# Stacked K and q with their slots interleaved: rows of a slot on every sixth partition, three rows of ones instead of a padded block

## The chip, the cores and the metric

The program runs on one core of one Trainium2 chip. The metric is the device time in microseconds, shown as the median of three runs. The core has five engines with instruction streams of their own: TensorE (PE, whose weight loads the profile lists as PEld), VectorE (DVE), ScalarE (ACT), GpSimd (POOL) and SyncE (SP). In this kernel every DMA is issued by SP, in one order, and the 16 DMA engines of the core carry them.

## The reference, cut to what matters

For 32 sequences (`B`) of 56 query tokens and 1500 context tokens with width 128, the reference computes `x + cross_attention(layernorm(x), ctx)` and then a second layer (self-attention and a mixture of eight experts) on the result. Only the first part is touched by the change:

```python
q = relu(queries @ Wq + bq); k = relu(keys @ Wk + bk); v = relu(values @ Wv + bv)   # 16 heads of 8
scores = einsum('bhqd,bhkd->bhqk', q, k) / sqrt(8)
attn = softmax(scores, axis=-1)
y = einsum('bhqk,bhkd->bhqd', attn, v)
x = x + relu(y @ Wo + bo)
```

Everything is float32 in the reference.

## The kernel before, in words

**Stacked operands.** The scores are made with bf16 matmuls that are as good as float32. A float32 number is cut into three bf16 parts, and a product of two such numbers is the sum of six part products, the "slots" (`K_PART = [0, 0, 0, 1, 1, 2]` says which part of K stands in a slot, `Q_PART` which part of q). A head has 8 numbers, and two heads (`h2`) are taken together, so a slot has 16 rows and the six slots have `ROWS = 96` rows, all contracted in one matmul. The 16 heads are 8 pairs (`g`, or `pair`).

- `kp` holds the three parts of K for a chunk of 500 context tokens, on 128 partitions (16 heads x 8 numbers), three buffers.
- `k_stack[128, 6, 8, 500]` is the stacked K, a ring of `PERIOD = 6` chunks. For each chunk SP issues six DMAs (L256), one per slot: each copies the 128 partitions x 500 of a part into 16 partitions x 8 x 500 of the stack. Before the change slot `s` is written to partitions `16*s` to `16*s+15`.
- `q_stack` holds the stacked q of all 32 sequences. It is made by `stack_q` (L282) once: 12 small DMAs for the first two sequences (`B_FIRST = 2`), then 12 larger ones for the other 30 (`q_stack<-qp`, 210 KB each, three at a time between the first K copies). Each writes 8 partitions.
- `q_max` and `q_turn` are the q of the sequence at work, copied out of `q_stack` by POOL (L347, L350).

**Two passes over the scores.** For a chunk `n` PE first makes the scores in one orientation (`max_scores`, L683: 8 matmuls of 96 rows x 500 columns), from which DVE takes the maximum per query (L443). When the three chunks of a sequence are done, the negated maxima, cut into three bf16 parts, are turned into rows by PE and put by ACT into `q_turn[96:99]` (L405), and the second orientation (`scores`, L666: 32 matmuls of 125 x 112 per chunk) adds them because the K side has rows of ones there. Before the change the whole block of partitions 96 to 127 (`SHIFT:128`) of `k_stack` is ones, `q_turn[99:128]` is zero, and the matmul contracts all 128 rows. ACT takes the exponential (L373) and PE multiplies with the values (`pv`, L699).

**The order of the work.** It is written out by hand: `steps` (L208) runs a step per chunk, six of them as a loop body, with the numbers `i` and `k` for chunk `6*i + k`. At a step with chunk `n`, the second scores are those of `n`, the maxima those of `n + 4`, the values (L725) those of `n + 5` and the keys (L715) those of `n + 6`. So the five steps ahead of chunk 0, `step(-1, 1)` to `step(-1, 5)`, only fill the pipeline. SP has its own order (L239): at a step it issues, where they are due, three of the large `q_stack` copies, the load of context chunk `n + 6` (`cT<-in_ctx`, 250 KB), the copy of the block of ones to the next ring place (L250, five times in all), and the six K copies of chunk `n + 5`, which wait for POOL to finish the cut of that chunk (`kcut_ready`, L254). PE's first `scores` waits for all five copies of the ones (`ones_spread`, L658).

**A chunk's way.** `cT` lands, PE makes keys (L715), ACT rectifies them twice (L393, L397), POOL cuts them in three instructions (L337, L338, L341), SP issues the six K copies (L256), they land, PE runs `max_scores` (L683).

Of the kernel before, what the change touches and what calls it, by code (L numbers as in the profile page):

```python
# [18 lines left out]
U32 = mybir.dt.uint32  # L19
# [8 lines left out]
PQ = 2 * SQ  # L28
CH = 500
TK = 125  # L30
# [3 lines left out]
PERIOD = 2 * CPB  # L34
# [5 lines left out]
NSLOT = len(K_PART)  # L40
ROWS = 16 * NSLOT
SHIFT = ROWS
SCALE = DK ** -0.5
TWO_ONES = 0x3F803F80
EPS_LN, EPS_RMS = 1e-5, 1e-6
# [16 lines left out]
def wait(eng, sem, value):  # L62

    if not isinstance(value, int) or value > 0:
        eng.wait_ge(sem, value)


def there(n, count=NCH):

    return not isinstance(n, int) or 0 <= n < count  # L70
# [16 lines left out]
def cross_attention(nc, ins, t):  # L87
# [8 lines left out]
    with ExitStack() as ctx:  # L96
# [6 lines left out]
        def sem(name):  # L103
            return ctx.enter_context(nc.semaphore(name))
# [49 lines left out]
        pool = sem("pool_chain")  # L154
        ident = sem("ident_ready")
        ones_ready = sem("ones_ready")
# [47 lines left out]
        def at(i, k):  # L204

            return i * PERIOD + k

        def steps(eng, step):  # L208

            for k in range(1, PERIOD):
                step(-1, k)
            for k in range(PERIOD):
                step(0, k)
            with eng.Fori(1, NCH // PERIOD - 1) as i:
                for k in range(PERIOD):
                    step(i, k)
            for k in range(PERIOD):  # L220
                step(NCH // PERIOD - 1, k)
# [3 lines left out]
        @block.sync  # L225
        def _(sp):
            def load_ctx(i, k):
                n = at(i, k)
                if there(n):
                    if isinstance(n, int):  # L230
                        src = ins["ctx"][n]
                    else:
                        src = ins["ctx"][bass.ds(sp.snap(n), 1)].rearrange("o d s -> (o d) s")
                    if isinstance(n, int) and n < 3:
                        return
                    wait(sp, vals_done, n - 2)
                    sp.dma_start(cT[:, k % 3, :], src).then_inc(ctx_loaded[k % 3], 16)

            def step(i, k):  # L239
                if isinstance(i, int) and i < 0 and k >= 2:  # L240
                    sp.wait_ge(q_zero, 3)
                    sp.wait_ge(q_ready, G)
                    sp.wait_ge(q_cut, G)
                    for j in range(3 * (k - 2), 3 * (k - 1)):
                        stack_q(j // 2, j % 2, slice(B_FIRST, B), q_rest_stacked)
                load_ctx(i, k + 6)
                n = at(i, k + 5)
                if isinstance(n, int) and 1 <= n < PERIOD:
                    sp.wait_ge(ones_ready, 1)
                    sp.dma_start(t.k_stack[SHIFT:128, n, :, :], t.k_stack[SHIFT:128, 0, :, :])\  # L250
                        .then_inc(ones_spread, 16)
                if there(n):
                    wait(sp, scores_done, 2 * NT * (n - 5))
                    sp.wait_ge(kcut_ready, n + 1)  # L254
                    for s in range(NSLOT):
                        sp.dma_start(t.k_stack[16 * s:16 * s + 16, (k + 5) % PERIOD, :, :],  # L256
                                     kp[:, (k + 5) % 3, K_PART[s], :]).then_inc(stack_loaded[(k + 5) % PERIOD], 16)


            x_rows = ins["x"].rearrange("(n par) q d -> par q n d", par=2)  # L260

            def load_x(pairs, done):
                for par in range(2):
                    sp.dma_start(t.x[64 * par:64 * par + SQ, pairs, :], x_rows[par][:, pairs, :]).then_inc(done, 16)
                    sp.dma_start(t.x[64 * par + SQ:64 * par + 64, pairs, :], x_rows[par][0:64 - SQ, pairs, :])\
                        .then_inc(done, 16)

            load_x(slice(0, 4), x_first)
            for dst, src in ((wq[:, :], ins["Wq"]), (bq[:, :], ins["bq"]), (t.wk[:, :], ins["Wk"]),
                             (t.bk[:, :], ins["bk"])):  # L270
                sp.dma_start(dst, src).then_inc(wqk_in, 16)
            load_x(slice(4, PAIRS), x_in)
            for n in range(3):
                sp.dma_start(cT[:, n, :], ins["ctx"][n]).then_inc(ctx_loaded[n], 16)
            for dst, src in ((t.wv[:, :], ins["Wv"]), (t.wo[:, :], ins["Wo"]),
                             (bv_col[:, :], ins["bv"].rearrange("a d -> d a")),
                             (t.neg_bv[:, :], ins["bv"].partition_broadcast(128)),
                             (bo_row[:, :], ins["bo"].partition_broadcast(128))):
                sp.dma_start(dst, src).then_inc(w_in, 16)
            sp.wait_ge(q_zero, 1)  # L280

            def stack_q(s, h2, batches, done):  # L282
                r = 16 * s + 8 * h2
                sp.dma_start(t.q_stack[r:r + 8, :, h2, batches, :].rearrange("p g b q -> p g (b q)"),
                             qp[64 * h2:64 * h2 + 64, Q_PART[s], batches, :].rearrange("p b q -> p (b q)"))\
                    .then_inc(done, 16)

            sp.wait_ge(q_ready, 1)
            sp.wait_ge(q_cut, 1)
            for s in range(NSLOT):  # L290
                for h2 in range(2):
                    stack_q(s, h2, slice(0, B_FIRST), q_stacked)
            step(-1, 0)
            steps(sp, step)

            for dst, src in ((t.g1[:, :], ins["g1"]), (t.g2[:, :], ins["g2"]), (t.ff_wq[:, :], ins["fWq"]),
                             (t.wvc[:, :], ins["Wvc"]), (t.ff_wo[:, :], ins["fWo"]), (t.wr[:, :], ins["Wr"]),
                             (t.ebias[:, :], ins["eb"].partition_broadcast(128))):
                sp.dma_start(dst, src).then_inc(ff_in, 16)
            for h in range(FH):  # L300
                sp.dma_start(t.wkc[:, h, :], ins["Wkc"]).then_inc(ff_in, 16)
            sp.wait_ge(w_in, 16 * 5)
            sp.wait_ge(ff_in, 16 * 11)

        @block.gpsimd
        def _(g):
# [6 lines left out]
                .then_inc(q_zero, 1)  # L313
            g.wait_ge(q_zero, 1)

            g.memset(t.k_stack[SHIFT:128, 0, :, :].bitcast(U32), TWO_ONES).then_inc(ones_ready, 1)
            g.wait_ge(ones_ready, 1)
            for c in range(2):
                z = t.q_stack[:, 4 * c:4 * c + 4, :, B_FIRST:B, :].rearrange("p g h b q -> p (g h) (b q)")
                g.memset(z.bitcast(U32), 0).then_inc(q_zero, 1)  # L320
                g.wait_ge(q_zero, 2 + c)
            g.memset(t.q_turn[SHIFT:128, :, :], 0.0).then_inc(pool, 1)
            g.wait_ge(pool, 2)

            def step(i, k):
                b = 2 * i + (k + 6) // 3
# [38 lines left out]
        def _(a):  # L365
            def exp(i, k, tile, half):
                n = at(i, k)
                if there(n):
                    j = 2 * NT * k + 2 * tile + half
                    a.wait_ge(scores_done, 2 * NT * n + 2 * tile + half + 1)  # L370
                    if half == 0:
                        wait(a, pv_done, NT * n + tile - 2)
                    a.activation(probs[0:TK, (NT * k + tile) % 3, HALF * half:HALF * (half + 1)],  # L373
                                 s_bank[j % 3][0:TK, 0:HALF], ACT.Exp, scale=SCALE).then_inc(probs_ready, 1)

# [7 lines left out]
            def step(i, k):  # L383
# [18 lines left out]
                if k % 3 == 2 and there(b, B):  # L402
                    for half, bank in enumerate((bank_a, bank_b)):
                        a.wait_ge(mrow_done, 2 * b + half + 1)
                        a.copy(t.q_turn[SHIFT:SHIFT + 3, (k + 1) // 3 % 2, HALF * half:HALF * (half + 1)],  # L405
                               bank[SHIFT:SHIFT + 3, 0:HALF]).then_inc(shift_ready, 1)
                exp(i, k, 3, 0)
# [241 lines left out]
        def _(pe):  # L649
            def scores(i, k, tile):  # L650

                n = at(i, k)
                if not there(n):
                    return
                if k % 3 == 0 and tile == 0:
                    b = 2 * i + k // 3
                    if isinstance(b, int) and b == 0:
                        pe.wait_ge(ones_spread, 16 * (PERIOD - 1))  # L658
                    pe.wait_ge(qturn_ready, b + 1)
                    pe.wait_ge(shift_ready, 2 * (b + 1))  # L660
                for half in range(2):
                    j = 2 * NT * k + 2 * tile + half
                    wait(pe, probs_ready, 2 * NT * n + 2 * tile + half - 2)
                    for p in range(4):
                        g = 4 * half + p
                        m = pe.matmul(s_bank[j % 3][0:TK, PQ * p:PQ * (p + 1)],  # L666
                                      t.k_stack[:, k % PERIOD, g, TK * tile:TK * (tile + 1)],
                                      t.q_turn[:, k // 3 % 2, PQ * g:PQ * (g + 1)], start=True, stop=True)
                    m.then_inc(scores_done, 1)

            def max_scores(i, k, pair):
# [57 lines left out]
            def max_rows(i, k):  # L729
# [8 lines left out]
                for half, bank in enumerate((bank_a, bank_b)):  # L738
# [4 lines left out]
                    for p in range(4):  # L743
                        m = pe.matmul(bank[SHIFT:SHIFT + 3, PQ * p:PQ * (p + 1)], max_cut[:, 4 * half + p, :],
                                      t.ident_b[0:PQ, 0:PQ], start=True, stop=True)
# [754 lines left out]
```

## Time and profile before

| | us |
|---|---|
| median of three runs (1139.65 to 1141.21) | 1141.08 |
| the profiled execution, from first to last instruction | 1139.0 |
| PE busy in it | 1013.4 (89%) |
| DVE / ACT / POOL busy | 863.6 / 591.0 / 409.8 |
| DMA: bytes moved, mean rate | 107.23 MB, 94 GB/s |

The profile has a page (busy times, the span in 40 slices, DMA queues and issues, the costliest groups of instructions) and views of the trace: the timeline of an engine, the waits (who waited for whom), the busy time by stretch, the DMA activity of a stretch in 40 slices. All times count from the first instruction. The profiled execution has a span 2.1 us (0.2%) below the median of the runs. [...]

### The profile page before, as it was taken

What the parts mean: (1) busy time and instruction counts of PE and PEld (TensorE: products, weight loads), DVE (VectorE), ACT (ScalarE), POOL (GpSimd) and SP (SyncE); (2) the same over time, 40 slices, a digit from 0 to 9 for tenths busy, and PEclk for the clock granted to TensorE, in tenths of its full rate; (3) what the DMA queues carried; (4) which work ended last, traced back from release to release, by engine and by line L of the source; (5) the groups of instructions that cost most, each with busy time, mean ns of one, the idle gap of its engine ahead of it and who ended that gap; (6) DMA issues with size and microseconds to landing.
All of it is one profiled execution on the core that took longest, in us unless ns stands there. A gap on an engine that the chain in (4) does not pass through costs nothing. (4 is left out here: it accounts for less than half of the span.)

```text
span 1139.0 us, 31858 instructions
## 1 busy us (share of the span) xinstructions
PE 1013.4 (89%) x11130; PEld 689.9 (61%) x11130; DVE 863.6 (76%) x2029; ACT 591.0 (52%) x1169; POOL 409.8 (36%) x378
## 2 busy tenths in 40 slices
PE   1523899999999999999999999999999999488998
PEld 0311566666666666666666666666666666276665
DVE  7613677777777787778787877777877873888998
ACT  1200565666666656666665656666656566254221
POOL 6311444444444444444444444444444430201000
PEclk9755899999999999999999999999999999798999
DMA  3688787888788888888887788887888870000001
GB/s 79 73 100 102 114 117 114 117 116 114 108 120 113 116 113 113 114 117 114 115 116 108 113 117 114 115 116 109 118 113 116 113 103 5 21 2 1 22 21 32
DMA packets 109582, 107.23 MB, mean 94 GB/s; under 512 B 14281, under 2 KB 108617, under 8 KB 109545
## 3 DMA queue, kind: packets, MB, share of 16 engines
q1 hardware_dynamic: 109544, 106.74, 66.9%
q8 instruction: 23, 0.38, 0.2%
q14 instruction: 15, 0.11, 0.0%
HBM read 28.01 MB, written 0.92 MB: 25 GB/s over the span
## 5 line engine op out<-in xcount | busy, mean ns | idle before, releaser
L443 DVE TENSOR_REDUCE max_part<-m_bank 112x1 f32<-112x500 f32 x768 | 506.8, 674 | 188.3 <-PE m_bank L683 179.1
L373 ACT ACTIVATE probs<-s_bank 125x448 f32<-125x448 f32 x768 | 375.5, 541 | 191.5 <-PE s_bank L666 189.3
L683 PE MATMUL m_bank<-k_stack,q_max 96*112 96x500 bf16 x768 | 307.8, 404 | 39.5 <-DMA k_stack<-kp 21.1
L337 POOL TENSOR_TENSOR kp<-k,kp 128x500 bf16<-128x500 f32 x96 | 109.2, 1137 | 520.5 <-ACT kp L397 440.5
L699 PE MATMUL y_sum<-probs,v_aug 125*25 125x168 f32 (+1 forms) x4608 | 255.3, 296 | 0.2 <-ACT probs L373 0.2
L666 PEld LDWEIGHTS s_bank<-q_turn,k_stack 128*125 128x125 bf16 x3072 | 225.4, 138 | 44.0 <-issue 20.4
L666 PE MATMUL s_bank<-q_turn,k_stack 128*125 128x112 bf16 x3072 | 246.4, 223 | 1.1 <-ACT q_turn L405 0.6
L699 PEld LDWEIGHTS y_sum<-probs,v_aug 125*25 125x25 f32 (+1 forms) x4608 | 136.2, 100 | 104.9 <-issue 65.5
L683 PEld LDWEIGHTS m_bank<-k_stack,q_max 96*112 96x112 bf16 x768 | 100.4, 131 | 125.5 <-issue 57.5
L393 ACT ACTIVATE k<-bank_b,bk 128x500 f32<-128x500 f32 x96 | 65.1, 678 | 204.7 <-PE bank_b L715 204.7
L715 PE MATMUL bank_b<-cT,wk 128*128 128x500 f32 x192 | 101.2, 609 | 28.7 <-DMA cT<-in_ctx 28.7
L725 PEld LDWEIGHTS bank_a<-wv,cT 128*125 128x125 f32 x768 | 102.7, 193 | 28.1 <-issue 24.2
L341 POOL TENSOR_TENSOR kp<-k_res,kp 128x500 bf16<-128x500 f32 x96 | 109.4, 1139 | 7.5
L338 POOL TENSOR_TENSOR k_res<-k,kp 128x500 f32<-128x500 f32 x96 | 109.5, 1141 | 0.0
L725 PE MATMUL bank_a<-wv,cT 128*125 128x128 f32 x768 | 103.1, 278 | 0.0
L526 DVE TENSOR_TENSOR v_aug<-bank_a,neg_bv 125x384 f32<-125x384 f32 x96 | 53.4, 556 | 21.8 <-PE bank_a L725 21.5
L397 ACT ACTIVATE kp<-bank_b,bk 128x500 bf16<-128x500 f32 x96 | 64.4, 671 | 0.0
L715 PEld LDWEIGHTS bank_b<-cT,wk 128*128 128x128 f32 x192 | 37.6, 198 | 33.3 <-DMA cT<-in_ctx 30.2
L1290 ACT ACTIVATE th<-ff_bank 128x448 f32<-128x448 f32 x36 | 19.5, 544 | 62.9 <-PE ff_bank L1407 62.9
L1415 PEld LDWEIGHTS ff_bank<-w,hid 128*128 128x128 f32 x288 | 38.4, 195 | 17.0 <-issue 16.8
L1415 PE MATMUL ff_bank<-w,hid 128*128 128x128 f32 x288 | 39.0, 280 | 3.0 <-DVE x L1187 3.0
L1187 DVE SCALAR_TENSOR_TENSOR x<-ff_bank,comb_e,x 128x128 f32<-128x128 f32 x144 | 40.1, 341 | 0.4 <-PE ff_bank L1415 0.3
(173 smaller groups left out, 809.1 us busy)
## 6 DMA issues: line engine op xcount, KB each, us to landing
k_stack<-kp SPq DMA_DIRECT2D x576, 125.0 KB, 4.6
cT<-in_ctx SPq DMA_DIRECT2D x96, 250.0 KB, 5.0
q_stack<-qp SPq DMA_DIRECT2D x12, 210.0 KB
w<-in_W SPq DMA_DIRECT2D x27, 64.0 KB, 2.0
k_stack<-k_stack SPq DMA_DIRECT2D x5, 250.0 KB, 22.9
out<-x SPq DMA_DIRECT2D x8, 112.0 KB
x<-in_x SPq DMA_DIRECT2D x2, 336.0 KB
x<-in_x SPq DMA_DIRECT2D x2, 112.0 KB
```

The source lines that it names most:

```text
L337: g.tensor_tensor(kp[:, k % 3, 1, :], k32[:, k % 2, :], kp[:, k % 3, 0, :], ALU.subtract)
L338: g.tensor_tensor(k_res[:, :], k32[:, k % 2, :], kp[:, k % 3, 0, :], ALU.subtract)\
L341: g.tensor_tensor(kp[:, k % 3, 2, :], k_res[:, :], kp[:, k % 3, 1, :], ALU.subtract)\
L373: a.activation(probs[0:TK, (NT * k + tile) % 3, HALF * half:HALF * (half + 1)], s_bank[j % 3][0:TK, 0:HALF], ACT.Exp, scale=SCALE).then_in ...
L393: a.activation(k32[:, k % 2, :], bank_b[:, 0:CH], ACT.Relu, bias=t.bk[:, 0:1])
L443: v.tensor_reduce(max_part[:, kk // CPB % 2, pair, kk % CPB:kk % CPB + 1], m_bank[pair % 2][0:PQ, 0:CH], AX_X, ALU.max).then_inc(max_read, 1)
L666: m = pe.matmul(s_bank[j % 3][0:TK, PQ * p:PQ * (p + 1)], t.k_stack[:, k % PERIOD, g, TK * tile:TK * (tile + 1)], t.q_turn[:, k // 3 % 2, ...
L683: pe.matmul(m_bank[pair % 2][0:PQ, 0:CH], q_max[:, kk // CPB % 2, PQ * pair:PQ * (pair + 1)], t.k_stack[0:ROWS, kk % PERIOD, pair, :], sta ...
L699: m = pe.matmul(y_bank[32 * col_tile:32 * col_tile + wd, col:col + SQ * cnt], t.v_aug[:, k % PERIOD, tile, vcol:vcol + wd], probs[0:TK, (N ...
L715: pe.matmul(bank_b[:, 0:CH], t.wk[:, :], cT[:, k % 3, :], start=True, stop=True).then_inc(keys_done, 1)
L725: m = pe.matmul(bank_a[0:TK, D * tile:D * (tile + 1)], cT[:, kk % 3, TK * tile:TK * (tile + 1)], t.wv[:, :], start=True, stop=True)
L1415: m = pe.matmul(down_bank[k % 2][:, D * n:D * n + D], hid[:, k % 3, 2 * n:2 * n + 2, :].rearrange("p n q -> p (n q)"), w2[:, k // G, :], s ...
```

## The change

The slots are interleaved: row `j` of slot `s` stands on partition `s + 6*j` of `k_stack` and `q_stack`, so the six slots still fill partitions 0 to 95, but the 16 rows that one K copy writes lie on every sixth partition, and so do the 8 rows that one `stack_q` copy writes. The order of the rows is the same on both sides of every matmul, so the sums are the same. The block of ones shrinks from 32 rows to the three that are used (`DEEP = 99`): in the memset, in the five copies and in the second score matmul, which now contracts 99 rows. The zeroing of `q_turn[96:128]`, one POOL instruction, is gone.

```diff
+DEEP = SHIFT + 3
@@ SP, step
-                    sp.dma_start(t.k_stack[SHIFT:128, n, :, :], t.k_stack[SHIFT:128, 0, :, :])\
+                    sp.dma_start(t.k_stack[SHIFT:DEEP, n, :, :], t.k_stack[SHIFT:DEEP, 0, :, :])\
                         .then_inc(ones_spread, 16)
...
                     for s in range(NSLOT):
-                        sp.dma_start(t.k_stack[16 * s:16 * s + 16, (k + 5) % PERIOD, :, :],
+                        sp.dma_start(t.k_stack[s:ROWS:NSLOT, (k + 5) % PERIOD, :, :],
                                      kp[:, (k + 5) % 3, K_PART[s], :]).then_inc(stack_loaded[(k + 5) % PERIOD], 16)
@@ SP, stack_q
-                r = 16 * s + 8 * h2
-                sp.dma_start(t.q_stack[r:r + 8, :, h2, batches, :].rearrange("p g b q -> p g (b q)"),
+                r = 8 * NSLOT * h2 + s
+                sp.dma_start(t.q_stack[r:8 * NSLOT * (h2 + 1):NSLOT, :, h2, batches, :]
+                             .rearrange("p g b q -> p g (b q)"),
@@ POOL, start
-            g.memset(t.k_stack[SHIFT:128, 0, :, :].bitcast(U32), TWO_ONES).then_inc(ones_ready, 1)
+            g.memset(t.k_stack[SHIFT:DEEP, 0, :, :].bitcast(U32), TWO_ONES).then_inc(ones_ready, 1)
...
-            g.memset(t.q_turn[SHIFT:128, :, :], 0.0).then_inc(pool, 1)
-            g.wait_ge(pool, 2)
@@ PE, scores
-                                      t.k_stack[:, k % PERIOD, g, TK * tile:TK * (tile + 1)],
-                                      t.q_turn[:, k // 3 % 2, PQ * g:PQ * (g + 1)], start=True, stop=True)
+                                      t.k_stack[0:DEEP, k % PERIOD, g, TK * tile:TK * (tile + 1)],
+                                      t.q_turn[0:DEEP, k // 3 % 2, PQ * g:PQ * (g + 1)], start=True, stop=True)
```

No DMA changes its place in SP's queue. SP's order at the start, from the first large q copies to the second context load, is this before (destination shape behind the names):

```order
L284 DMA q_stack<-qp 8x8x1680 x3
L250 DMA k_stack<-k_stack 32x4000
L256 DMA k_stack<-kp 16x8x500 x6
L284 DMA q_stack<-qp 8x8x1680 x3
L237 DMA cT<-in_ctx 128x500
L250 DMA k_stack<-k_stack 32x4000
L256 DMA k_stack<-kp 16x8x500 x6
L284 DMA q_stack<-qp 8x8x1680 x3
L237 DMA cT<-in_ctx 128x500
```

And this in the changed kernel, whose lines stand one further down:

```order
L285 DMA q_stack<-qp 8x8x1680 x3
L251 DMA k_stack<-k_stack 3x4000
L257 DMA k_stack<-kp 16x8x500 x6
L285 DMA q_stack<-qp 8x8x1680 x3
L238 DMA cT<-in_ctx 128x500
L251 DMA k_stack<-k_stack 3x4000
L257 DMA k_stack<-kp 16x8x500 x6
L285 DMA q_stack<-qp 8x8x1680 x3
L238 DMA cT<-in_ctx 128x500
```

Only the copies of the ones have another shape; the K and q copies have the shape they had, on other partitions.

## Rows read from the trace of the kernel before

**Rows 1.** Busy time by stretch: engines (instructions), granted PE clock, DMA share, GB/s.
```profile
171.00:500.00 329.00, 323.66 (x3791) 220.90 (x3789) 260.18 (x595) 202.81 (x405) 145.72 (x135) 1.00 0.82 115
...
43.80:123.50 79.70, 30.80 (x79) 15.47 (x80) 24.41 (x47) 6.11 (x11) 15.11 (x14) 0.53 0.84 100
```
**Rows 2.** Waits of 171 to 912 us: total us, times, longest us.
```profile
PE m_bank L683 <- DMA k_stack<-kp: 0.2, 1, 0.2
```
**Rows 3.** Waits of 43 to 123.5 us, same columns.
```profile
PE bank_b L715 <- DMA cT<-in_ctx: 28.7, 3, 10.9
PE m_bank L683 <- DMA k_stack<-kp: 19.8, 3, 14.2
```
**Rows 4.** Timeline of the start: start us, us, instruction, [idle before it <- releaser].
```profile
78.62 2.04 PE L715 MATMUL bank_b<-cT,wk 128*128 128x500 f32 x2 [9.84 <-DMA cT<-in_ctx]
...
84.31 1.13 POOL L341 TENSOR_TENSOR kp<-k_res,kp 128x500 bf16<-128x500 f32 x1
...
86.74 1.25 PE L683 MATMUL m_bank<-k_stack,q_max 96*112 96x500 bf16 x2 [0.35 <-DVE max_part L443]
...
98.89 2.04 PE L715 MATMUL bank_b<-cT,wk 128*128 128x500 f32 x2 [10.89 <-DMA cT<-in_ctx]
...
116.70 2.04 PE L715 MATMUL bank_b<-cT,wk 128*128 128x500 f32 x2 [7.93 <-DMA cT<-in_ctx]
...
123.46 0.64 PE L666 MATMUL s_bank<-q_turn,k_stack 128*125 128x112 bf16 x8 [0.59 <-ACT q_turn L405]
```
**Rows 5.** Timeline of SP's DMA issues at the start.
```profile
43.83 2.25 SPq L284 DMA_DIRECT2D q_stack<-qp  x3
...
54.95 0.45 SPq L237 DMA_DIRECT2D cT<-in_ctx  x1
...
85.47 3.81 SPq L256 DMA_DIRECT2D k_stack<-kp  x6
```
**Rows 6.** DMA issues of 0 to 140 us: count, KB each, median us to landing.
```profile
k_stack<-kp SPq DMA_DIRECT2D x42, 125.0 KB, 7.0
q_stack<-qp SPq DMA_DIRECT2D x12, 210.0 KB
cT<-in_ctx SPq DMA_DIRECT2D x9, 250.0 KB, 7.5
k_stack<-k_stack SPq DMA_DIRECT2D x5, 250.0 KB, 22.9
```
**Rows 7.** DMA issues of the page, same columns.
```profile
w<-in_W SPq DMA_DIRECT2D x27, 64.0 KB, 2.0
```
**Rows 8.** DMA share in tenths and GB/s, 66 to 86 us in 40 slices.
```profile
DMA  9989999457545539999689554465656555564655
GB/s 52 56 44 58 96 100 86 56 74 81 54 47 54 60 54 149 174 122 166 67 96 132 96 164 134 88 108 56 88 64 78 76 68 86 71 93 81 74 54 54
```
**Rows 9.** The same of 36 to 42 us, and its packets.
```profile
DMA  7998999999999999989999999999999951000000
GB/s 153 213 267 180 167 180 113 107 113 113 100 167 140 93 107 120 107 93 180 113 113 107 100 113 100 160 147 113 107 107 100 87 54 13 0 0 0 0 0 0
DMA packets 718, 0.64 MB, mean 106 GB/s; under 512 B 81, under 2 KB 718, under 8 KB 718
```
**Rows 10.** The same of 10 to 14 us.
```profile
GB/s 226 166 196 116 161 146 71 161 71 100 80 175 135 131 170 140 186 175 266 281 326 345 325 405 300 311 297 317 353 278 333 278 290 255 260 184 170 149 154 149
DMA packets 1041, 0.86 MB, mean 216 GB/s; under 512 B 240, under 2 KB 1041, under 8 KB 1041
```
**Rows 11.** Timeline of POOL at the start.
```profile
15.76 1.59 POOL L322 MEMSET q_turn<- 32x1792 bf16 x1
...
25.93 1.13 POOL L337 TENSOR_TENSOR kp<-k,kp 128x500 bf16<-128x500 f32 x1 [8.58 <-ACT kp L397]
```
**Rows 12.** Weight loads by line and shape: busy us, mean ns, idle before and its releasers.
```profile
L666 PEld LDWEIGHTS s_bank<-q_turn,k_stack 128*125 128x125 bf16 x3072 | 225.4, 138 | 44.0 <-issue 20.4 <-ACT probs L373 5.4 <-DMA k_stack<-k_stack 0.9
L683 PEld LDWEIGHTS m_bank<-k_stack,q_max 96*112 96x112 bf16 x768 | 100.4, 131 | 125.5 <-issue 57.5 <-DVE max_part L443 45.6 <-DMA k_stack<-kp 17.2
```

## The prediction

> **What bounds the kernel now.** I read the busy times by stretch first. From 171 to 500 us PE is busy 323.66 of 329 us, at the full clock, while the DMA engines are at 0.82 of theirs [rows 1]. The waits of the whole middle (171 to 912 us) show what that DMA load costs PE: 0.2 us [rows 2]. So the middle is bound by PE, and a faster transfer is worth nothing there. From 43.8 to 123.5 us it is the other way round: PE works 30.8 of 79.7 us, at a granted clock of 0.53, and DMA is at 0.84 [rows 1]. The waits of this stretch put 28.7 us of PE's idle time on context chunks that have not landed and 19.8 us on K copies [rows 3], 48.5 us together. The timeline shows how they repeat: the keys of chunks 3, 4 and 5 start at 78.62, 98.89 and 116.70, each as a `cT` lands, after 9.84, 10.89 and 7.93 us of waiting, and the second scores, with which the full pipeline begins, start at 123.46 [rows 4]. The context of chunk 3 was issued at 54.95 [rows 5] and is used at 78.62: it stood for some 23 us behind other transfers on the DMA engines. The start is a DMA queue being worked off.
>
> What is slow in that queue is read from its rates. Between 71.0 and 73.5 us (slices 11 to 15 of 0.5 us) what is left is mostly q copies: the share is 0.3 to 0.5 and the rate 47 to 60 GB/s [rows 8]. I take that as eight engines, one for each of the eight rows a q copy writes, at 54 GB/s: 6.8 GB/s per engine. From 37 us on one set of K copies runs alone, on all engines, and the rate sits at 87 to 180, mostly near 110 GB/s [rows 9], again 6.9 per engine. But the engines can do more. Loading contexts into 128 partitions they move 216 GB/s over a stretch (13.5 per engine) and about 300 in its second half (19) [rows 10]. And it is no limit of copying within SBUF: the same K set begins with slices of 213 and 267 GB/s, at shares of 0.9, before it falls to 110 [rows 9]. What the slow cases have in common is a destination of 8 or 16 neighbouring partitions.
>
> [...]
>
> **The change part by part.**
>
> *K and q copies on every sixth partition.* Sizes: a q set (three copies of 210 KB) is 645 kB, a K set (six of 125 KB) 768 kB, a context or an old copy of the ones 256 kB [rows 6]. Between one context and the next SP queues a K set, a q set, a context and a copy of the ones. Before, on the engines that carry the q copies: 645/54 = 11.9, 768/110 = 7.0, and 1.2 each for context and ones at 216 GB/s, together 21.3 us; the keys of chunks 3, 4, 5 are 20.3 and 17.8 us apart [rows 4]. The first of them: the q set is issued at 43.83 [rows 5], an unhindered DMA lands 2.0 us after its issue [rows 7], and ahead of the context stand two q sets, one K set and one copy of the ones: 43.83 + 2.0 + 23.8 + 7.0 + 1.2 + 1.2 = 79.0 against 78.62 measured. So the sum describes the start to 2 or 3 us.
>
> After, with a rate of r per engine (q on 8 engines, K and contexts on 16, the ones as 3 x 8 kB on three):
> - r = 13.5, the mean of [rows 10]: q 6.0, K 3.6, context 1.2, ones 0.6, a block of 11.4. The context of chunk 3 lands at 43.83 + 2.0 + 12.0 + 3.6 + 1.2 + 0.6 = 63.2, that of chunk 5 at 86.0.
> - r = 19, the fast half of it: q 4.2, K 2.5, context 0.8, ones 0.4, a block of 7.9. The context of chunk 3 lands at 57.9, but the blocks are then shorter than PE's own step. From keys to the end of the next four maxima, where the next keys stand, PE needs 86.74 + 1.25 - 78.62 = 9.4 us at the low clock [rows 4]. So the keys of chunk 5 start at 57.9 + 18.8 = 76.7.
>
> From the keys of chunk 5 to the second scores it is 123.46 - 116.70 = 6.8 us [rows 4]. The scores then start at 92.8 or 83.5 instead of 123.46: 30.7 or 40.0 us saved. The K sets need not be waited for in this: POOL ends the cut 84.31 + 1.13 - 78.62 = 6.8 us after the keys [rows 4], SP issues the set in 3.81 us [rows 5], and it is used in the step after. If PE's clock rises earlier since it idles less, each step is shorter by at most the half of two keys matmuls and some values, a microsecond or two; not counted.
>
> Nothing in the trace has this destination pattern, so the bounds are no gain (6.8 per engine, as now) and 40 us. I take r = 15, nearer to the slow row, because [rows 10] is a load from HBM while K and q are read from SBUF too: q 5.4, K 3.2, context 1.1, ones 0.5, block 10.2; contexts of chunks 3 and 5 at 61.4 and 81.8, scores at 88.6. Saved: 34.9 us.
>
> *Ones, 3 rows for 32.* Five copies shrink from 256 kB to 24 kB; in the sum. The last one is awaited by the first scores; it is issued before the K set that follows it, so it lands ahead of 88 us. The memset of the first block keeps its length per partition.
>
> *POOL's memset of `q_turn`.* It ends at 17.35, and POOL then idles 8.58 us for ACT [rows 11]: 0.
>
> *99 rows for 128 in the second scores.* The weight loads go by columns: 138 ns for 125 columns with 128 rows, 131 ns for 112 with 96 rows [rows 12], 1.10 and 1.17 ns a column, with no gain from fewer rows. A load by rows would be 107 ns, 95 us less over 3072 of them; a dearer partial group of rows would add. I take 0, since the two rows differ in the wrong sense for a gain by rows.
>
> *The middle.* DMA falls from 0.82 to perhaps 0.4. PE waited 0.2 us for it: 0.
>
> The sum against the profiled execution: 1139.0 - 34.9 = 1104.1, and 2.1 us more for the median, **1106**.
>
> **The rivals.**
> - *Another limit just behind (partial gain).* The reading side, or collisions between slots, hold the engines at 9 GB/s: q 9.0, K 5.3, the rest 2.7, block 17.0; contexts at 71.8 and 105.8, scores at 112.6, 10.9 saved, 1130. For it: eight neighbours are read by each engine. Against it: the slices of 213 and 267 GB/s in a K set.
> - *It does not do what it says.* The rate belongs to SBUF copies as such, and only the ones shrink, 0.6 us in each of four blocks: some 3 us, 1138. For it: q and K have the same rate per engine. Against it: the same slices.
> - *More than the start.* The middle gains too, because PE's loads were slowed by the DMA writes or by the rows: below 1096. For it: PE's busy time does not show what slows a matmul. Against it: weight loads of 96 and 128 rows cost the same by column.
> - *Slower.* The second scores pay for a contraction of 99 rows, whose last group of 32 is filled by three: 3072 weight loads and matmuls on an engine with 1.6% idle time, so each nanosecond is 3.1 us. From 11.4 ns per pair the 34.9 us are gone; at 20 ns the kernel is 26.5 us slower, 1168. For it: no matmul of the trace contracts a count like 99 with three rows in its last group. Against it: 96, 125 and 128 rows all go through at a price that follows columns.
>
> **How the numbers follow.** Forecast (31 to 40 us at the start) 0.80; partial 0.09; nothing 0.04; more 0.03; slower 0.04. A change under 0.2% (2.3 us) is what the runs of this kernel cannot tell from none. Faster is the first, second and fourth and a part of the third, 0.94; same 0.02; slower 0.04. The forecast's own range is 1101 to 1110. Widened upward for the partial gain and downward for an earlier clock, it is 1095 to 1119.
>
> **What would show it.** Right: in a q stretch the rate is over 100 GB/s at half the engines; the DMA share of the middle falls to about half while PE stays at 98%; keys of chunks 3 to 5 stand 9 to 11 us apart, the second scores start between 83 and 93 us, and from there on the two kernels run alike, shifted. Wrong: a DMA share of the middle that stays near 0.82, keys that still wait 8 to 11 us, or matmuls of the second scores that are longer than before.

## The result, and the profile after

The changed kernel takes 1101.11 us (median of four runs, 1099.46 to 1104.22) against 1141.05 of the kernel before: a ratio of 0.9655, 95% interval 0.9639 to 0.9672. It is 40 us faster where 34.9 were forecast. Its profiled execution has a span of 1099.0 us, 40.06 less than before. Set side by side from the start of the second scores' first exponential, the two spans differ in three places:

| stretch | before, us | after, us | saved |
|---|---|---|---|
| start to the first exponential | 124.63 | 86.98 | 37.65 |
| from there to chunk 90 of 96 | 805.82 | 801.14 | 4.68 |
| chunks 90 to 95 | 33.28 | 35.61 | -2.33 |
| the rest | 175.28 | 175.23 | 0.05 |

Busy time by stretch of the changed kernel, columns as in [rows 1]:

```profile
43.80:83.40 39.60, 25.04 (x68) 13.42 (x69) 21.46 (x40) 4.98 (x8) 12.59 (x12) 0.67 0.67 172
131.00:460.00 329.00, 323.96 (x3813) 221.48 (x3815) 261.51 (x599) 203.57 (x408) 145.70 (x135) 1.00 0.44 115
902.80:909.60 6.80, 6.80 (x69) 4.39 (x61) 2.02 (x8) 2.93 (x6) 0.00 (x0) 0.50 0.01 4
```

The start is half as long and its DMA rate went from 100 to 172 GB/s. In the middle the same 115 GB/s now occupy 0.44 of the DMA engines instead of 0.82: the same bytes, half the time per byte. The third row is a stretch in which PE worked without a gap at a granted clock of 0.50, half the full one; it comes back below.

The waits of 43 to 83.4 us (total us, times, longest), against [rows 3]:

```profile
PE bank_b L715 <- DMA cT<-in_ctx: 5.1, 2, 2.9
PE m_bank L683 <- DMA k_stack<-kp: 2.9, 1, 2.9
```

Of 48.5 us that PE waited for DMA there, 8.0 are left. The timeline of PE (start us, us, instruction, idle before it and its releaser) shows the keys of chunks 3, 4 and 5 and the first second scores, as [rows 4] did:

```profile
59.38 2.03 PE L715 MATMUL bank_b<-cT,wk 128*128 128x500 f32 x2 [2.88 <-DMA cT<-in_ctx]
...
67.69 1.88 PE L715 MATMUL bank_b<-cT,wk 128*128 128x500 f32 x2
...
79.22 2.04 PE L715 MATMUL bank_b<-cT,wk 128*128 128x500 f32 x2 [2.26 <-DMA cT<-in_ctx]
...
85.81 0.64 PE L666 MATMUL s_bank<-q_turn,k_stack 99*125 99x112 bf16 x8 [0.58 <-ACT q_turn L405]
```

Keys stand 8.3 and 11.5 us apart instead of 20.3 and 17.8, and those of chunk 4 wait for no transfer at all. SP's issues, against [rows 5]:

```profile
42.80 2.27 SPq L285 DMA_DIRECT2D q_stack<-qp  x3
...
53.15 0.91 SPq L238 DMA_DIRECT2D cT<-in_ctx  x1
...
66.22 3.80 SPq L257 DMA_DIRECT2D k_stack<-kp  x6
```

The context of chunk 3 lands some 6 us after its issue, where it took 23.7. The strip of DMA share (tenths) and GB/s, 48 to 62 us in 40 slices, answers to [rows 8]:

```profile
DMA  6899799998976553555967747799989999965555
GB/s 211 251 256 220 189 226 200 223 217 192 234 140 123 140 143 154 202 173 163 180 176 269 201 154 240 247 248 294 237 194 211 214 229 194 229 134 111 155 169 166
```

In slices at half the share (5) the rate is 111 to 202 GB/s, where it was 47 to 60 [rows 8]: read as eight engines at work, that is 14 to 25 GB/s each instead of 7. By the single packets of the trace, a q packet (3360 bytes) now takes 190 ns in the mean (17.7 GB/s per engine) and 140 in the median; before, 488 and 494. A K packet (1000 bytes, 200 to 700 us) went from 118 to 59 ns in the mean.

The second scores' matmuls and weight loads (busy us, mean ns, idle before and its releasers): first the matmuls of the kernel before, then both of the changed kernel, whose weight loads stand against [rows 12]:

```profile
L666 PE MATMUL s_bank<-q_turn,k_stack 128*125 128x112 bf16 x3072 | 246.4, 223 | 1.1 <-ACT q_turn L405 0.6 <-ACT probs L373 0.5
```
```profile
L666 PE MATMUL s_bank<-q_turn,k_stack 99*125 99x112 bf16 x3072 | 247.8, 224 | 1.1 <-ACT q_turn L405 0.6 <-ACT probs L373 0.5
L666 PEld LDWEIGHTS s_bank<-q_turn,k_stack 99*125 99x125 bf16 x3072 | 226.7, 139 | 44.6 <-issue 21.4 <-ACT probs L373 5.8
```

A weight load with 99 rows takes 139 ns, with 128 it took 138; a matmul takes 224 ns and took 223.

### The profile page after: what moved, and what is told of

Read it like the earlier page. It is cut to its first block and busy times, and to the rows that moved or that the text cites. A ratio compares the mean times of both kernels' runs of the same rounds, so it can differ in the third digit from the quotient of the medians.

```text
span 1099.0 us, 31857 instructions
## 1 busy us (share of the span) xinstructions
PE 1008.4 (92%) x11130; PEld 687.9 (63%) x11130; DVE 862.7 (78%) x2029; ACT 590.6 (54%) x1169; POOL 408.2 (37%) x377
## 5 line engine op out<-in xcount | busy, mean ns | idle before, releaser
L683 PE MATMUL m_bank<-k_stack,q_max 96*112 96x500 bf16 x768 | 304.0, 398 | 27.0 <-DVE max_part L443 22.5
L666 PEld LDWEIGHTS s_bank<-q_turn,k_stack 99*125 99x125 bf16 x3072 | 226.7, 139 | 44.6 <-issue 21.4
L666 PE MATMUL s_bank<-q_turn,k_stack 99*125 99x112 bf16 x3072 | 247.8, 224 | 1.1 <-ACT q_turn L405 0.6
L1290 ACT ACTIVATE th<-ff_bank 128x448 f32<-128x448 f32 x36 | 19.3, 542 | 61.4 <-PE ff_bank L1407 61.4
```

The source lines that it names most:

```text
L666: m = pe.matmul(s_bank[j % 3][0:TK, PQ * p:PQ * (p + 1)], t.k_stack[0:DEEP, k % PERIOD, g, TK * tile:TK * (tile + 1)], t.q_turn[0:DEEP, k ...
L683: pe.matmul(m_bank[pair % 2][0:PQ, 0:CH], q_max[:, kk // CPB % 2, PQ * pair:PQ * (pair + 1)], t.k_stack[0:ROWS, kk % PERIOD, pair, :], sta ...
```

## The experiments

The change has three separable parts (K copies, q copies, ones), so the first four kernels each hold one part apart. Then come kernels on which spacings of rows are slow, and on SP's order. For all of them the table has, from the profile, the start of the second scores and the time from the first exponential to that of chunk 90, and from the runs the median in us (the ratio is to the kernel before on the same chip, 1140.47 to 1141.08 us there). The two without an interval ran once:

| kernel | scores start | to chunk 90 | median us | ratio, 95% interval |
|---|---|---|---|---|
| before | 123.46 | 805.82 | 1141.05 | |
| after | 85.81 | 801.14 | 1101.11 | 0.9639 to 0.9672 |
| ones only | 115.88 | 806.25 | 1136.13 | 0.9944 to 0.9972 |
| K only | 108.70 | 801.13 | 1122.31 | 0.9835 to 0.9886 |
| q only | 97.24 | 807.63 | 1117.61 | 0.9779 to 0.9811 |
| padded | 89.06 | 801.43 | 1101.14 | 0.9642 to 0.9669 |
| two apart | 92.61 | 801.14 | 1104.86 | 0.9672 to 0.9701 |
| four apart | 87.30 | 801.31 | 1101.37 | 0.9642 to 0.9682 |
| q four apart | 86.57 | 801.30 | 1098.79 | |
| q eight apart | 90.56 | 801.14 | 1109.48 | |
| q last | 85.47 | 802.90 | 1100.44 | 0.9643 to 0.9685 |
| before, q last | 124.13 | 808.50 | 1143.67 | 1.0013 to 1.0034 |
| ahead | 76.94 | 801.42 | 1090.51 | 0.9552 to 0.9596 |

**Ones only.** The changed kernel with neighbouring rows for K and q again; what is left is three rows of ones, 99 rows and no memset.

```
-  t.k_stack[s:ROWS:NSLOT, ...]               # K copies
+  t.k_stack[16 * s:16 * s + 16, ...]
-  r = 8 * NSLOT * h2 + s                     # q copies
-  t.q_stack[r:8 * NSLOT * (h2 + 1):NSLOT, ...]
+  r = 16 * s + 8 * h2
+  t.q_stack[r:r + 8, ...]
```

> Three rows of ones, a contraction of 99 rows and no zeroing of q_turn, but the slots on 16 neighbouring partitions as before. Theory (the start is a DMA queue slowed by neighbouring destinations, and in the loop PE waits 0.27 us per six chunks for a K set that lands late): the start is shorter by some 3 us, for five copies of the ones that shrink, the loop keeps its 53.86 us per six chunks; about 1137 us. Rival (the middle gains from 99 rows): the loop falls to 53.59 us per six chunks and the time to about 1133 us.

It is faster by 4.5 us than the kernel before on its chip (1136.13 against 1140.58). The first scores of the second phase:

```profile
115.88 0.64 PE L665 MATMUL s_bank<-q_turn,k_stack 99*125 99x112 bf16 x8 [0.58 <-ACT q_turn L404]
```

They start 7.6 us earlier, so with slow K and q copies the smaller copies of the ones are worth more at the start than my 3 us. (The median gains only 4.5; the profile has a fall of PE's clock near its end, described in the last section, that costs it 3.0.) From the first exponential to chunk 90 it is no faster than before (806.25 against 805.82): 99 rows instead of 128 give PE nothing, as their 139 ns per load say.

**K only and q only.** Each takes one of the two copies back to neighbouring rows. K and q rows then no longer match, so both pair rows that do not belong together; the amounts of work are the same. In the excerpts below a semicolon joins two lines.

```
K only:  -  r = 8 * NSLOT * h2 + s ; t.q_stack[r:8 * NSLOT * (h2 + 1):NSLOT, ...]
         +  r = 16 * s + 8 * h2    ; t.q_stack[r:r + 8, ...]
q only:  -  t.k_stack[s:ROWS:NSLOT, ...]
         +  t.k_stack[16 * s:16 * s + 16, ...]
```

> Only K is interleaved; q stays on neighbouring partitions, so the scores pair wrong rows and only the time counts. Theory: a q set still takes 11.9 us, a block between two contexts some 16 us instead of 21; the second scores start near 111 us, and the loop falls to 53.59 us per six chunks since the K sets land early: about 1125 us. Rival (the rate is that of copies within SBUF whatever the partitions): no gain but that of the ones, 1137 us.

> Only q is interleaved; K stays on neighbouring partitions, so the scores pair wrong rows and only the time counts. Theory: a block takes some 13 us, the second scores start near 95 us, and the loop keeps its 53.86 us per six chunks with the K set of ring place 4 landing just before its first matmul: about 1113 us. Rival (the K copies alone hold the start): 1135 us or more.

K only saves 18.3 us, q only 23.0, against the same 1140.58; each has the smaller copies of the ones in it too, which alone gave 4.5. The DMA queue's row of 200 to 800 us (packets, MB, share of 16 engines) for before, K only and q only, in this order:

```profile
q1 hardware_dynamic: 67340, 68.47, 82.3%
```
```profile
q1 hardware_dynamic: 67776, 68.85, 43.2%
```
```profile
q1 hardware_dynamic: 67275, 68.40, 82.5%
```

The share of the middle belongs to the K copies alone, and so do the 4.7 us there. Every kernel whose K rows are spread needs 801 to 803 us from the first exponential to chunk 90; every one with neighbouring K rows needs 806 to 809. The place is one step of six. From the first exponential of a chunk to that of the next, a loop of six chunks takes 9.25, 9.73, 8.40, 9.00, 8.67 and 8.79 us before (medians over the rounds), and after 9.00, 9.72, 8.40, 9.00, 8.67 and 8.79: the first step alone lost some 0.25 us. Over the 14 rounds that follow the first one this is 3.7 of the 4.68 us. Another 0.87 is lost in the first round, between chunks 2 and 5, where the waits of 124 to 171 us show a single one of 0.8 us for K copies; that stretch lies ahead of the one that [rows 2] covers. By the semaphore events of the trace, the last of the six K copies that the first step needs landed 0.135 us before the first matmul that reads it in before, the same in each of those 14 rounds, which is what an engine shows that stands ready and waits; in q only it is the same. After the change, and in K only, it is there 2.7 us ahead. PE's timeline at this step, before and then after:

```profile
391.53 0.67 PE L666 MATMUL s_bank<-q_turn,k_stack 128*125 128x112 bf16 x8
392.27 0.41 PE L683 MATMUL m_bank<-k_stack,q_max 96*112 96x500 bf16 x1
```
```profile
351.76 0.67 PE L666 MATMUL s_bank<-q_turn,k_stack 99*125 99x112 bf16 x8
352.27 0.38 PE L683 MATMUL m_bank<-k_stack,q_max 96*112 96x500 bf16 x1
```

From the scores' start to the maxima's it is 0.74 us in before and 0.51 after, which is 0.23 us of the loss. In before the maxima start 0.07 us after the modelled end of the scores, too little for the view to print a wait; but after the change, where nothing holds them up, the maxima start 0.16 us ahead of that modelled end.

**Padded.** The kernel before with spread K and q rows; the 32 rows of padding, their copies and memset stay, and so do 128 rows in the scores.

```
-  t.k_stack[16 * s:16 * s + 16, ...]
+  t.k_stack[s:ROWS:NSLOT, ...]
-  r = 16 * s + 8 * h2 ; t.q_stack[r:r + 8, ...]
+  r = 8 * NSLOT * h2 + s ; t.q_stack[r:8 * NSLOT * (h2 + 1):NSLOT, ...]
```

> K and q interleaved, but the padded block of 32 rows of ones, its copies, the zeroing of q_turn and the contraction of 128 rows are kept. Theory: 1 to 3 us over the changed kernel, about 1103 us, all of it at the start; the loop has 53.59 us per six chunks. Rival (99 rows make the middle faster): the loop has 53.86, and the time is 1105 us or more.

```profile
89.06 0.67 PE L667 MATMUL s_bank<-q_turn,k_stack 128*125 128x112 bf16 x8 [1.57 <-DMA k_stack<-k_stack]
```

In its profile the scores start 3.2 us later than in the changed kernel, 1.57 of them for the last big copy of the ones; the medians are the same, 1101.14 and 1101.11. Both kernels' runs scatter over 4 us, so what the ones are worth on top of spread rows is under what these runs tell apart. What can be measured of the change is the spread of K and q.

**Two apart, four apart.** Suppose that groups of four neighbouring partitions share a path: then rows two apart should be half as good, and four apart as good as six. In the second kernel only slots 0 to 3 are four apart; slots 4 and 5 are two apart there too.

```
two apart:   +  r = 32 * (s // 2) + s % 2           ; t.k_stack[r:r + 31:2, ...]
             +  r = 32 * (s // 2) + s % 2 + 16 * h2 ; t.q_stack[r:r + 15:2, ...]
four apart:  +  r, d = (s, 4) if s < 4 else (60 + s, 2)
             +  t.k_stack[r:r + 15 * d + 1:d, ...]
             +  r, d = (s + 32 * h2, 4) if s < 4 else (60 + s + 16 * h2, 2)
             +  t.q_stack[r:r + 7 * d + 1:d, ...]
```

> As the changed kernel, but two slots share a block of 32 partitions: the rows of a slot are two partitions apart, so no two of its rows are neighbours, but every group of four partitions gets two of the 16. Theory (groups of four partitions share a write path): engines meet two and two, so the DMA share of the middle, 0.82 before and 0.43 after the change, comes to 0.50 or more, and the q sets take longer: second scores near 90 us, about 1104 us. Rival (only directly neighbouring partitions hinder each other): DMA share 0.43 and 1101 us.

> As the changed kernel, but the rows of slots 0 to 3 are four partitions apart on partitions 0 to 63, one in each group of four, and those of slots 4 and 5 two apart on 64 to 95. [...] Rival (only the group of four counts): four of six slots are free, DMA share 0.43 to 0.46, and the q sets, whose eight rows lie in eight groups, are as fast as in the changed kernel; about 1101 us.

The first scores of the second phase, two apart and then four apart:

```profile
92.61 0.64 PE L667 MATMUL s_bank<-q_turn,k_stack 99*125 99x112 bf16 x8 [0.58 <-ACT q_turn L406]
```
```profile
87.30 0.64 PE L667 MATMUL s_bank<-q_turn,k_stack 99*125 99x112 bf16 x8 [0.58 <-ACT q_turn L406]
```

At the start the supposition holds: two apart is 6.8 us later than the changed kernel, with q packets of 246 ns in the mean (median 232); four apart is 1.5 later, with 205 (132). A packet of 132 ns is 25 GB/s on one engine, 232 ns is 14.5, and the 494 of before 6.8: by an estimate from these times, with one engine for each row, four engines on a group together carry 27, two 29, one alone 25. In the middle I had expected a share of at least 0.50 two apart, and got 43.5%, as the rival had it; four apart it is 43.3%; K packets take 59 ns in the mean in both, as in the changed kernel, so the K copies show no sharing at all. An explanation, argued and not tested: SP needs 3.80 us to issue six K copies, 0.63 each, so 128 kB leave per 0.63 us, 203 GB/s over 16 engines, 25 GB/s for two of them, and what a group carries, 27 to 29, is just above it. The q copies alone show what near rows cost: 494 ns for neighbours, 232 two apart, 132 four apart. Groups of four fit the ratios, 3.7 and 1.8 to the 132 ns; where a group begins, or whether it is only a distance under four that counts, these runs do not tell.

**q four apart, q eight apart.** Only the q copies are moved, so that their rows no longer match K's. In the second, eight of the twelve copies have rows c, c + 8, ... c + 56, so that each row has a partner 32 above or below it.

```
four apart:   +  c = 2 * s + h2 ; r = 32 * (c // 4) + c % 4
              +  t.q_stack[r:r + 29:4, ...]
eight apart:  +  c = 2 * s + h2 ; r, d = (c, 8) if c < 8 else (56 + c, 4)
              +  t.q_stack[r:r + 7 * d + 1:d, ...]
```

> K as in the changed kernel; the eight rows of every q copy are four partitions apart, within 32 partitions, one in each of eight groups of four; the scores pair wrong rows and only the time counts. Theory (groups of four): no two engines meet, the q sets are at least as fast as in the changed kernel and the second scores start at 84 to 86 us.

> As the run before it, but the eight rows of 8 of the 12 q copies are eight partitions apart on partitions 0 to 63, so that four pairs of them lie 32 partitions apart; wrong rows again. [...] Rival (only the group of four counts): no later than there by more than 1 us.

```profile
59.69 2.03 PE L716 MATMUL bank_b<-cT,wk 128*128 128x500 f32 x2 [3.33 <-DMA cT<-in_ctx]
...
86.57 0.64 PE L667 MATMUL s_bank<-q_turn,k_stack 99*125 99x112 bf16 x8 [0.58 <-ACT q_turn L406]
```
```profile
63.55 2.04 PE L716 MATMUL bank_b<-cT,wk 128*128 128x500 f32 x2 [4.77 <-DMA cT<-in_ctx]
...
90.56 0.64 PE L667 MATMUL s_bank<-q_turn,k_stack 99*125 99x112 bf16 x8 [0.58 <-ACT q_turn L406]
```

The wider spacing is the slower one, by 4.0 us at the start, where the rival allowed 1, with a median q packet of 238 ns against 132. (The two times differ by 10.7 us; 4.4 of it is again the fall of the clock of the last section, in the profile of eight apart, and 2.5 lies behind chunk 95.) Four apart starts 0.8 us after the changed kernel, where I had expected it no later. It is not closeness alone that counts: of the distances that the second kernel has and the first has not, 32 is the nearest, and its rows are written as slowly as rows two apart (238 and 232 ns). The runs do not tell 32 from 40, 48 and 56, which come with it.

**q last.** In SP's step of the start, the q copies move behind the context, the ones and the K set, in the changed kernel and in the kernel before.

```
 def step(i, k):
-    if isinstance(i, int) and i < 0 and k >= 2: ... stack_q(...)
     load_ctx(i, k + 6)
     ...                                     # ones, K set
+    if isinstance(i, int) and i < 0 and k >= 2: ... stack_q(...)
```

> The changed kernel, with SP's order turned at the start: in a step the context, the ones and the K set are issued first and the three q copies after them. Theory (what is left of the start is contexts and K sets that stand behind q copies): the 8.1 us that PE still waits for DMA go, the second scores start some 7 us earlier, near 79 us; about 1094 us. Rival (PE's own steps and the cut of K hold the start now): second scores at 84 us or later, 1099 us or more.

> The same turn of SP's order in the kernel before, with its neighbouring partitions. Theory: one q set less stands ahead of each context, 12 us of queue, so the second scores start near 112 us, and the middle keeps its wait; about 1129 us. So order alone gives less than a third of what the partitions give. Rival (the order is the whole cause): second scores below 100 us.

Both missed: the changed kernel stays where it was (1100.44), the kernel before gets 0.24% slower. PE's wait ahead of the first scores, in the changed kernel so turned and in the kernel before so turned:

```profile
85.47 0.74 PE L666 MATMUL s_bank<-q_turn,k_stack 99*125 99x112 bf16 x8 [2.63 <-DMA k_stack<-k_stack]
```
```profile
124.13 1.10 PE L666 MATMUL s_bank<-q_turn,k_stack 128*125 128x112 bf16 x8 [13.06 <-DMA k_stack<-k_stack]
```

In the kernel before the keys of chunk 3 do come 13 us earlier (65.55), but the last copy of the ones now stands behind the last q set, and the scores wait 13 us for it. The queue is as long as before, and the copy at its end is the one that is waited for. So this turn of the order does not mend the slow start; the order of the next run was not tried in the kernel before.

**Ahead.** The changed kernel with SP's steps of the start turned further: the ones one step early, then the K set, then the context one step early, and the q copies last (in words, not the code):

```
 if fill: ones of chunk n + 1 (before: n)
 K set of chunk n
 if fill: load_ctx(i, k + 7)   (before: k + 6, ahead of the K set)
 if fill and k >= 2: the three q copies
```

> The changed kernel, with SP's order of the start turned further: in a step of the start SP issues the ones of the next chunk, the K set, the context one step ahead, and the three q copies last. Theory (in the run with the q copies last each context still stood behind the q set of the step before, and the last ones behind the last q set): the waits for contexts and ones go, the keys of chunks 3 to 5 stand at PE's own 8 to 9.4 us, the second scores start near 78 us; about 1093 us. Rival (the queue only moves the wait to the K sets): second scores at 83 us or later, 1098 us or more.

```profile
53.17 1.85 PE L719 MATMUL bank_b<-cT,wk 128*128 128x500 f32 x2
61.67 1.88 PE L719 MATMUL bank_b<-cT,wk 128*128 128x500 f32 x2
71.19 1.88 PE L719 MATMUL bank_b<-cT,wk 128*128 128x500 f32 x2
76.94 0.64 PE L670 MATMUL s_bank<-q_turn,k_stack 99*125 99x112 bf16 x8 [0.58 <-ACT q_turn L409]
```

The time is 1090.51 us, faster than both kernels: 0.9574 of before (0.9552 to 0.9596), below the interval of the changed kernel. No key waits for a context any more, and keys stand 8.5 and 9.5 us apart, PE's own step. Which of the three moves is worth how much was not tried, beyond that the q copies alone give nothing.

## Why the prediction was right, and which terms were off

*The bound of the start* was read rightly: a queue of transfers, slow per byte. Its shortening alone is 37.65 of the 40.06 us, and K only and q only show both copies in it.

*The rate r* was the mis-sized term there: I took 15 GB/s per engine, which gave 34.9 us. The q packets show 17.7 in the mean. The start came out 2.75 us better. The keys of chunk 3 stood at 59.38 instead of 61.4; 1.0 of these 2.0 us is the first large q set, which SP issued at 42.80 instead of 43.83, and the other 1.0 goes with the higher rate. From the keys of chunk 3 to those of chunk 5 it was 19.8 us instead of 20.4, half bound by the queue: chunk 4 waited for no transfer, chunk 5 waited 2.26 us. From there to the scores it was 6.6 instead of 6.8. The fast row was read too high: in its second half [rows 10] has 274 GB/s, 17.1 per engine and not 19. The slow end, 31 us at 13.5 GB/s per engine, did not come: half of the q packets of the trace ran at 24 GB/s or more. The 9 GB/s of the rival "another limit just behind" stands in no row and no run; that the reading side holds the engines was not tried.

*The middle* is the step that failed: "PE waited 0.2 us for it: 0". It was worth 4.7 us. The row behind it [rows 2] is right as a row: one wait of 0.2 us was long enough to be put down to the K copies. A stall of a quarter of a microsecond that comes back every six chunks hid under the modelled ends of the matmuls, and the first round, with 0.87 us, lay ahead of the stretch. The share of 0.82 was a sign that I passed over: around that step the queue is 87.5% busy (383.7 to 392.2 us), and 45.7% after. K only and q only show that the K copies cause it. It is a small piece of the rival "more than the start", by another mechanism than the two named there: not slower loads but a late transfer.

*The 99 rows* cost and gave nothing, as argued: 139 ns against 138 per load, 224 against 223 per matmul, and the loop of ones only is not shorter. So the rival on the slow side fell.

*The ones* were thought to be worth 0.6 us in each of four blocks. Where the copies of K and q are slow the scores start 7.6 us earlier with them and the median gains 4.5; once those copies are fast, nothing is measurable. The memset on POOL was not tried by itself.

*"From there on the two kernels run alike"* failed at the end of the loop too, where the changed kernel's profile loses 2.3 us. From 902.8 to 909.6 us PE is busy 6.80 of 6.80 us with a granted clock of 0.50, the lower of the two levels in its clock records (1.00 and 0.50); that is no effect of the spread, since kernels with spread rows and no such fall (K only, two apart, q last, ahead) need 32.6 us for chunks 90 to 95, and before needs 33.3.

Two of the errors add up (2.75 and 4.7) and one goes the other way (2.3), so the time is 4.9 below the forecast, at the low end of the forecast's own range. That it still lies inside owes something to luck: the 4.7 us of the middle had no place in that range, and the loss at the end of the loop, which has nothing to do with the argument, took back half of them.

## What to carry to other kernels

The share of the DMA engines is not their throughput: divide the rate by the engines that work, and where copies into neighbouring partitions run at a fraction of what a load into all 128 reaches (here 54 and 110 GB/s against 216), spread their rows as far as the layout allows, and try more than one distance: here a q packet took 494 ns in the median with neighbouring rows, 232 two apart, 132 four apart and 140 six apart, but 238 where eight rows stood eight apart, with partners 32 and more away. Before calling a transfer hidden because the waits show nothing, compare the steps of a loop with each other and look how long before its use the last copy lands; here a margin of 0.135 us that was the same in 14 rounds was that of an engine that stood waiting. In this kernel, moving the q copies about in the full queue only moved the wait; once the queue was shorter, another order gained 0.8% more.

## What the runs showed of the hardware that was not expected

The granted clock of PE fell to 0.50, its lower level, in dense work near the end of the loop in the profiles of three kernels, and not in those of the ten others. In the changed kernel's profile the stretch ahead of the fall has PE busy 11.82 of 12.80 us at the full clock:

```profile
890.00:902.80 12.80, 11.82 (x139) 7.79 (x140) 10.76 (x29) 5.70 (x13) 0.00 (x0) 1.00 0.31 73
```

Its only waits there are 0.32 and 0.62 us for DVE; the kernel before has the same two at 943 us, and no fall. Ones only (36.32 us for chunks 90 to 95) and q eight apart (37.00) show a fall as well. Against the 32.6 us of spread rows without a fall (33.3 of neighbouring ones) it costs 3.0 to 4.4 us, which is near the 4 to 7 us by which the runs of most kernels with spread rows differ. In the five runs of ahead the mean granted clock falls from 0.977 (1089.08 us) to 0.966 (1096.06 us) as the time rises, so executions of one kernel differ in it; whether by the same fall is not shown. The three profiles with a fall are all of kernels that contract 99 rows, of which seven others show none; the three that contract 128 rows show none. What decides it is open.
